# Norms, turns, row product and half of the first chain step laid between the eight weight pieces of a broadcast stage

**Profile.** The page is one execution under the profiler, slowest core; times in us unless marked ns, Lnnn a source line. Parts: engine busy times, 40 slices in busy tenths (PEclk is TensorE's granted clock), DMA queues, the critical chain, the costliest instruction groups (busy, mean ns, idle before and its releaser), DMA issues. The chain is left out here.

```text
span 1257.8 us, 15681 instructions; the slowest of 8 cores (1244.9 to 1257.8 us)
## 1 busy us (share of the span) xinstructions
PE 898.5 (71%) x5216; PEld 443.8 (35%) x5216; DVE 906.5 (72%) x1515; ACT 666.0 (53%) x1252; POOL 404.6 (32%) x378
## 2 busy tenths in 40 slices
PE   2787778886254667775889577788776686868957
PEld 0233333333121223322543223344434553326534
DVE  5557777677487778888888768978958697755650
ACT  3666554564365456764497455543655423754621
POOL 3522131221255235543565333300000005953800
PEclk9668778989577788997899889999877797988969
DMA  8100100000263020113841100001220002423500
GB/s 225 52 1 0 26 9 17 18 17 18 100 194 126 9 68 26 35 35 124 262 142 34 59 1 18 1 1 67 101 100 22 1 1 88 147 76 114 158 9 17
DMA packets 28683, 79.14 MB, mean 63 GB/s; under 512 B 6174, under 2 KB 7839, under 8 KB 24636
## 3 DMA queue, kind: packets, MB, share of 16 engines
q1 hardware_dynamic: 22188, 67.38, 16.9%
q10 hardware_dynamic: 6416, 10.76, 3.2%
HBM read 69.20 MB, written 0.52 MB: 55 GB/s over the span
## 5 line engine op out<-in xcount | busy, mean ns | idle before, releaser
L288 POOL TENSOR_SCALAR ss_below<-ss_unit 128x1024 uint8<-128x1024 f32 x256 | 291.0, 1137 | 481.1 <-PE psum L314 414.0
L311 PE MATMUL psum<-ss_stack,ss_minus 128*64 128x512 f16 x1024 | 239.6, 432 | 147.8 <-ACT ss_error L358 109.8
L394 DVE TENSOR_REDUCE ss_errors<-ss_error 128x16 f32<-128x1024 f32 x256 | 300.1, 1212 | 43.7 <-ACT ss_error L358 39.1
L358 ACT ACTIVATE ss_error<-psum 128x512 f32<-128x512 f32 x512 | 272.9, 607 | 72.2 <-PE psum L314 50.0
L314 PE MATMUL psum<-ss_below,ss_add 128*64 128x512 fp8e4 x1024 | 237.2, 426 | 0.0
L311 PEld LDWEIGHTS psum<-ss_stack,ss_minus 128*64 128x64 f16 x1024 | 70.2, 117 | 302.6 <-issue 236.1
L314 PEld LDWEIGHTS psum<-ss_below,ss_add 128*64 128x64 bf16 x1024 | 73.5, 120 | 31.0 <-issue 18.6
L2322 POOL CAST gq_ident<-ident 128x128 f16<-128x128 f32 x1 | 0.3, 289 | 229.7 <-POOLq L64 229.7
L776 PE MATMUL psum<-gat_probs_t,gat_feat 128*64 128x512 f32 (+1 forms) x128 | 58.6, 615 | 12.8 <-ACT gat_sum_t L888 12.8
L1873 DVE MAX8 th_top<-th_work 128x8 f32<-128x512 f32 x80 | 54.8, 686 | 0.1
L1875 DVE MATCH_REPLACE8 th_work<-th_top,th_work 128x512 f32<-128x512 f32 x80 | 54.1, 676 | 0.0
(11 more groups left out here) (461 smaller groups left out, 1839.5 us busy)
## 6 DMA issues: line engine op xcount, KB each, us to landing
ss_w<-in_w_quantised SPq DMA_DIRECT2D x16, 512.0 KB, 3.9
ss_stack<-ss_halves ACTq DMA_DIRECT2D x64, 128.0 KB, 2.4
bf_whole<-in_d_w SPq DMA_DIRECT2D x4, 1024.0 KB, 7.4
le_store<-in_d_w SPq DMA_DIRECT2D x4, 1024.0 KB
lw_wq<-in_Wq SPq DMA_DIRECT2D x4, 1024.0 KB, 8.2
out_weights<-in_Wo SPq DMA_DIRECT2D x4, 1024.0 KB, 6.5
ss_w<-in_w_quantised SPq DMA_DIRECT2D x4, 1024.0 KB, 4.9
ss_unit<-in_w_quantised SPq DMA_DIRECT2D x4, 1024.0 KB, 5.7
```

The costliest lines, as they stand in the source:

```text
L288: self.nc.gpsimd.tensor_scalar(self.below[:, n % self.RING, :], self.unit[:, g % self.UNITS, :], -1.0 / (FIRST + s), QMAX, ALU.mult, ALU.a ...
L311: nc.tensor.matmul(acc[half(row), :], self.minus[:], self.stack[:, g % self.UNITS, row, at], start=True, stop=False)
L358: self.nc.scalar.activation(self.error[:, n % self.ERRORS, k * 512:(k + 1) * 512], self.psum[:, self.bank_of[2 * n + k], :], ACT.Square, b ...
L394: nc.vector.tensor_reduce(self.errors[:, g % 2, :, s], self.blocks(self.error[:, n % self.ERRORS, :]), AX.X, ALU.add).then_inc(self.summed, 1)
```

**Old kernel.**

- time, median of three: 1264.35 us (1263.92 to 1270.85)
- profiled execution: 1259.6 us, span of its slowest core 1257.8 us
- spans of the eight cores: 1244.9 to 1257.8 us
- TensorE / VectorE / ScalarE / GpSimd busy: 71% / 72% / 53% / 32% of the span
- DMA: 79.14 MB, mean 63 GB/s
- the stage of the change: about 334 to 580 us of the span

**Reference program.**

```python
def _L0_ffn_ref(x, in_gamma, in_beta, agg_w, agg_b, ...):
    x_norm = layer_norm(x, in_gamma, in_beta)
    thought = x_norm[:, -1, :] @ agg_w + agg_b          # one row of 512
    for _ in range(4):
        t = layer_norm(thought, pn_gamma, pn_beta)
        t = gelu(t @ d1_w + d1_b)                       # 512 -> 2048
        thought = thought + (t @ d2_w + d2_b)           # 2048 -> 512
    broadcast = (thought @ bc_w + bc_b)[:, None, :]
    gate = sigmoid(x @ gate_w + gate_b)
    return layer_norm(x + gate * broadcast, out_gamma, out_beta)
...
# the second block's feed-forward part quantises its weights first:
for s in np.linspace(0.4, 1.0, 16):                     # per 64 values, keep the best s
    deq = clip(round(wb / (base * s)), -15, 15) * base * s
    err = sum((deq - wb) ** 2)
```

**Patch.** Every piece now has two places for other work, after three slots and after two more, sixteen places in all, counted by `at`. The two norms, the turns, the row product, the first state norm, the first `d1` product with its turn back and GELU, and the two rows of the gate product stand at such places. The first chain step keeps only its `d2` half, and its eight slots of the `d1` half are now among the pieces (40 in place of 32; 92 in the stage as before). `thought` and `normed` get a tile of their own, since their old place is a piece buffer. The sigmoid of the gate stands behind the copy of the first `d2` product. Functions such as `mean`, `inner`, `root`, `centre`, `hidden_sum` hold what the loops held before.

```diff
@@ -1062,11 +1062,12 @@
 
 
     STEPS = 4
-    PIECE_SLOTS, LAST_SLOTS = 4, 4
+    PIECE_SLOTS, LAST_SLOTS = (3, 2), 4
     D1_SLOTS, GELU_SLOTS, LOW_SLOTS, D2_SLOTS, ROW_SLOTS = 3, 2, 3, 3, 3
     BACK_SLOTS = GELU_SLOTS + LOW_SLOTS
     STEP_SLOTS = D1_SLOTS + BACK_SLOTS + D2_SLOTS + ROW_SLOTS
-    SLOTS = 2 * DC * PIECE_SLOTS + STEPS * STEP_SLOTS + LAST_SLOTS
+    IN_PIECES = 2 * DC * sum(PIECE_SLOTS)
+    SLOTS = IN_PIECES + STEPS * STEP_SLOTS - D1_SLOTS - BACK_SLOTS + LAST_SLOTS
     WAYS, WIDTH = 4, 32
...
-        thought = whole[1][0:1, 0:D]
-        normed = whole[1][0:1, D:2 * D]
+        line = st.sbuf("bf_line", [1, 2, D])
+        thought = line[:, 0, :]
+        normed = line[:, 1, :]
...
-                    search.slots(search.sp_slot, sp, PIECE_SLOTS)
+                    search.slots(search.sp_slot, sp, sum(PIECE_SLOTS))
                 sp.wait_ge(rows_mm, 1)
                 sp.dma_start(bc[:], w["bc_w"]).then_inc(bc_loaded, 16)
-                search.slots(search.sp_slot, sp, SLOTS - 2 * DC * PIECE_SLOTS)
+                search.slots(search.sp_slot, sp, SLOTS - IN_PIECES)
...
-                search.slots(search.pe_slot, pe, 2 * DC * PIECE_SLOTS)
-                pe.wait_ge(loaded, 16 * LOADS)
-                for t in range(OT):
...
-                turn(0)
-                pe.wait_ge(turned_ready, 1)
-                rows(turned, agg, DC)
-                turn(1)
...
+                for n in range(2 * DC):
+                    for half, count in enumerate(PIECE_SLOTS):
+                        search.slots(search.pe_slot, pe, count)
+                        at = 2 * n + half
+                        if at == 5:
+                            turn(0)
+                        if at == 6:
+                            pe.wait_ge(loaded, 16 * LOADS)
+                            pe.wait_ge(turned_ready, 1)
+                            rows(turned, agg, DC)
+                        if at == 8:
+                            turn(1)
+                        if at == 9:
+                            pe.wait_ge(filled, 1)
+                            mean(0)
+                        if at == 10:
+                            variance(0)
+                        if at == 12:
+                            pe.wait_ge(piece_low, DC)
+                            inner(0)
+                        if at == 13:
+                            turn_back(0)
+                        if at in (14, 15):
+                            gate_row(at - 14)
+
+                for s in range(STEPS):
+                    if s:
+                        mean(s)
+                        search.slots(search.pe_slot, pe, 1)
+                        variance(s)
+                        search.slots(search.pe_slot, pe, 1)
+                        inner(s)
+                        search.slots(search.pe_slot, pe, D1_SLOTS)
+                        turn_back(s)
+                        search.slots(search.pe_slot, pe, BACK_SLOTS)
+                    else:
+                        pe.wait_ge(piece_low, 2 * DC)
...
+                for n, (_, high, _) in enumerate(pieces):
+                    act.wait_ge(piece_loaded[n % 2], 16 * (n // 2 + 1))
+                    nc.scalar.activation(high, whole[n % 2][:], ACT.Copy).then_inc(piece_high, 1)
+                    for half, count in enumerate(PIECE_SLOTS):
+                        search.slots(search.act_slot, act, count)
+                        at = 2 * n + half
+                        if at == 3:
+                            root(0)
+                        if at == 4:
+                            root(1)
+                        if at == 11:
+                            root(2)
+                        if at == 12:
+                            copy_wide(0)
+                        if at == 14:
+                            gelu(0)
+                copy_wide(1)
+                for t in range(OT):
+                    act.wait_ge(gpre_ready, t + 1)
+                    nc.scalar.activation(gate[:, t, :], gate[:, t, :], ACT.Sigmoid).then_inc(gate_ready, 1)
+                search.slots(search.act_slot, act, D2_SLOTS)
+                for s in range(1, STEPS):
+                    search.slots(search.act_slot, act, 1)
+                    root(s + 2)
+                    search.slots(search.act_slot, act, ROW_SLOTS - 1)
+                    copy_wide(2 * s)
+                    search.slots(search.act_slot, act, D1_SLOTS)
+                    gelu(s)
+                    search.slots(search.act_slot, act, BACK_SLOTS)
+                    copy_wide(2 * s + 1)
+                    search.slots(search.act_slot, act, D2_SLOTS)
...
+                for n, (_, high, low) in enumerate(pieces):
+                    dve.wait_ge(piece_high, n + 1)
+                    nc.vector.tensor_tensor(low, whole[n % 2][:], high, ALU.subtract).then_inc(piece_low, 1)
+                    for half, count in enumerate(PIECE_SLOTS):
+                        search.slots(search.dve_slot, dve, count)
+                        at = 2 * n + half
+                        if at == 2:
+                            deviation1(x_last, 1e-5)
+                        if at == 3:
+                            norm1(0, thought, x_last)
+                            deviation1(thought, 1e-6)
+                        if at == 4:
+                            dve.wait_ge(loaded, 16 * LOADS)
+                            norm1(1, normed, thought)
+                            scaled(IN_G, IN_B)
+                        if at == 5:
+                            dve.wait_ge(turned_mm, 1)
+                            nc.vector.tensor_copy(turned[:], psum[:, SMALL, 0:DC]).then_inc(turned_ready, 1)
+                        if at == 7:
+                            dve.wait_ge(rows_mm, 1)
+                            nc.vector.tensor_tensor(normed, psum[0:1, SMALL, :], rows1[:, AGG_B, :],
+                                                    ALU.add).then_inc(normed_ready, 1)
+                        if at == 8:
+                            dve.wait_ge(filled, 1)
+                            dve.wait_ge(turned_mm, 2)
+                            nc.vector.tensor_copy(state[:], psum[:, SMALL, 0:DC]).then_inc(state_ready, 1)
+                        if at == 9:
+                            centre(0)
+                        if at == 10:
+                            spread_of(0)
+                        if at == 11:
+                            norm_state(0)
+                        if at == 13:
+                            hidden_sum(0)
+                        if at == 14:
+                            hidden_low(0)
+                dve.wait_ge(piece_low, 2 * DC)
+                for t in range(OT):
+                    dve.wait_ge(gate_mm, t + 1)
+                    nc.vector.tensor_tensor(gate[:, t, :], psum[:, GATE + t, :], rowsp[:, 0, :],
+                                            ALU.add).then_inc(gpre_ready, 1)
+                for s in range(STEPS):
+                    if s:
+                        centre(s)
+                        spread_of(s)
+                        norm_state(s)
+                        search.slots(search.dve_slot, dve, ROW_SLOTS + D1_SLOTS)
+                        hidden_sum(s)
+                        search.slots(search.dve_slot, dve, GELU_SLOTS)
+                        hidden_low(s)
+                        search.slots(search.dve_slot, dve, LOW_SLOTS)
+                    search.slots(search.dve_slot, dve, D2_SLOTS)
```

More of the change, by code:

```diff
@@ L1189, in _, with gate_row @@
             def _(pe):
-                search.slots(search.pe_slot, pe, 2 * DC * PIECE_SLOTS)
-                pe.wait_ge(loaded, 16 * LOADS)
-                for t in range(OT):
+                def gate_row(t):
                     for c in range(DC):
@@ L1222, in spread, with mean, variance @@
                     last.then_inc(wide_mm, 1)
-                for s in range(STEPS):
+                def mean(s):
                     pe.wait_ge(state_ready, s + 1)
-                    if s == 0:
-                        pe.wait_ge(filled, 1)
                     nc.tensor.matmul(psum[:, SMALL, 0:DC], minus_mean[:], state[:], start=True, stop=True).then_inc(mean_mm, 1)
-                    search.slots(search.pe_slot, pe, 1 if s else 0)
+                def variance(s):
                     pe.wait_ge(squares_ready, s + 1)
@@ L1232, in _, with inner, turn_back @@
                                      start=True, stop=True).then_inc(var_mm, 1)
-                    search.slots(search.pe_slot, pe, 1 if s else 0)
+                def inner(s):
                     pe.wait_ge(turned_ready, s + 2)
-                    if s == 0:
-                        pe.wait_ge(piece_low, 2 * DC)
                     spread(lambda way, c: turned_parts[:, c, :], lambda part, way, c: d1[part][:, c, way * D:(way + 1) * D])
-                    search.slots(search.pe_slot, pe, D1_SLOTS)
+                def turn_back(s):
                     pe.wait_ge(wide_copied, 2 * s + 1)
@@ L1242, in _ @@
```

(27 more changed lines are left out.)

**After the run.** Faster: a run takes 1.2% less time than it did.

The changed kernel took 1247.95 us (median of four runs, 1246.44 to 1297.17) against 1264.13 us of the kernel before, measured again beside it. The ratio is 0.9884, 95% interval 0.9845 to 0.9923, so about 15 us or 1.2% less. Some runs, with a lower granted clock on one die or both, are some per cent longer; the medians count them and the ratios leave them out.

The account below looks back on a forecast made before the run. VectorE was taken to set the pace in this stage; packing its 94.67 us of work more densely saves 10 to 15 us, loads and hand-overs count as nothing, so 1264.35 - 12 = 1252 us, range 1245 to 1262.

Parts of the forecast that it names:

- the hole behind the pieces: From 427 to 446 us, after the weight pieces: VectorE 47% busy, GpSimd idle, no search slot running; longest wait 5.04 us.
- The change removes no work.: In this stage the search slots stay 92 in all; eight move from the first chain step to the pieces.
- The gain reaches the end.: What follows the stage waits for it on the same engines, so 12 us less there gives 1252 us overall.
- The sum: From 341 to 465 us, VectorE's 94.67 us of work packs into 114 or 109 us; 12 us less was forecast.
- The density term: VectorE's busy share from 341 to 465 us: 83% as at the pieces saves 10 us, 87% saves 15.
- Better loads and costlier hand-overs cancel.: At the pieces, five slots hide part of ScalarE's 4.7 us waits; fixed hand-overs briefly starve the search; together taken as nothing.
- The way to the other side: About nine chain hand-overs each cost the search 2 us refilling accumulator banks: 18 us lost against 12 gained, about 1270 us.

**Why the prediction was right, and which of its steps were not.**

The main cause of the measured gain: a serial chain of small steps that used to run with no other work beside it now runs under the scale search. Before, VectorE, the engine that sets the pace, waited 13.4 us in that chain on core 1 of the profiled execution (9.6 in norms, turns and row product, 3.9 at the first half step), while GpSimd had nothing to do for 19 us. After, it waits at none of these places, and 3.8 us of new waits stand behind the pieces (0.8 for the gate product, 3.0 where the search starts again). A second, smaller cause stands beside it: VectorE's waits for weight pieces fell from 9.5 to 2.3 us on that core. The eight cores' median from the first weight piece to the end of chain step one fell from 130.0 to 111.0 us, and the rest of the kernel kept its length (678.3 and 677.7 us), so the time fell from 1264.13 to 1247.95 us.

- "In this stage VectorE sets the pace, and the hole behind the pieces is idle time that search work can fill." Right. Moving the norms, turns, row product, state norm and gate product alone between the pieces, with the half step left behind them, gives 112.9 us for that stretch and 1247.65 us in all. The half step with its eight slots gives the last 1.9 us. The gate product was not tried by itself, so its share of the 17.1 us is open.
- "The change removes no work." Right: VectorE has 1515 instructions and 907 us busy in both.
- "The gain reaches the end." Right for the median core. The slowest core gained 14.4 us in the stretch (130.4 to 115.9), since its VectorE waits 5.9 us before pieces (2.33 + 3.53) and 5.2 us for TensorE behind them (2.49 + 2.68), where core 1 waits 2.3 and 2.2. Its second gate row took 5.40 us at a granted clock of 0.68, against 3.70 at 1.00.
- The sum, 12 us by packing VectorE's 94.67 us of work at 83 to 87% busy. Too small; about 15 to 16 were measured. The density term was mis-sized: the stretch is now 90% busy. 83% was no property of interleaved search work; two waits for late weight pieces, 9.5 us together, were in it.
- "Better loads and costlier hand-overs cancel." This step failed on both sides, and they did not cancel. The loads: VectorE's waits for pieces fell from 9.5 to 2.3 us. They were late for another reason than I gave. It was not mainly that four slots are too short for a load; two piece loads stood in SyncE's list behind a load of the search that waits for VectorE. With only that order changed in the kernel before, the stretch took 122.4 us and the kernel 1253.48 us (ratio 0.9926, 0.9897 to 0.9956). With only five slots for each piece, and the chain unmoved, it was slower: 137.4 us, and 1273.13 us in all. The hand-overs: one of them, the first turn, stopped TensorE for 5.4 us and cost VectorE 1.0 us at the fifth piece (1.0 to 2.6 over the cores), and new waits of 3.8 us came behind the pieces. On core 1 that makes 8.3 us less waiting for late loads (9.5 to 1.2) against 4.8 us of new waits, a net of 3.5 us where the forecast had nothing. It is near the 3 us by which 12 fell short. That errors of this size left so little is in part luck.
- The way to the other side, hand-overs of 2 us each. It did not come, but it is real and is kept off by the placing: with TensorE's and ScalarE's hidden steps one place earlier, next to VectorE's, the stretch took 123.7 us and the kernel 1259.73 us. That is 12.7 us lost, where the forecast had named 18.

How the 19.0 us divide depends on the order in which one counts. With the loads put right first, the chain between the pieces is worth 11.4 us (122.4 to 111.0); with the loads late, 19.0, since the chain's work on VectorE then also fills the time in which a piece is awaited. On the medians the loads are worth 7.6 us before the change and nothing after it. The second figure has the clock in it: with both changes six of eight cores ran the second gate row at the lower clock, 5.4 us in place of 3.7, with the change alone two. Among cores at the full clock there, both changes together took 108.6 and 109.3 us and the change alone 110.1 to 112.8, so about 2 us of the loads remain. At least 11.4 us are thus the gain of the change itself.

What stays open: why the low clock fell on the second gate row on two cores of one kernel and on six of the other, and what a longer lead at the first turn would give. Neither was tried. The 1.3 us before the fifth piece that stays with its load on time is read from the rows as a hand-over: TensorE stood 5.67 us at the first turn for VectorE, and ScalarE 4.17 us behind it.

**What to carry to other kernels.**

A serial chain of small steps belongs under bulk work of the pacing engine, but each hidden step needs a lead: place the helper engines' half of a hand-over one block of bulk work after the pacing engine's half. Here the lead made 12.7 us of a gain of 19.0. One place was still too short at the first turn, where VectorE's half is a whole norm and TensorE stood 5.4 us for it. Before pricing such a change, look into the queue that issues loads: one load that waits for a semaphore holds all behind it, and the time it costs is shown at another engine, as a wait for a transfer. When two fixes fill the same idle time, measure them two by two; their gains did not add (7.6 and 19.0 made 19.0, or about 21 on the two cores where the clock stayed at its full level).

**What the runs showed of the hardware that I had not expected.**

- The granted clock of TensorE decides small remainders: the same eight f32 matmuls of a gate row took 3.70 us at a mean granted clock of 1.00 and 5.39 us at 0.68. With the loads put right in the changed kernel, this took back what had been gained there.
- A stop of TensorE of 4.5 to 7 us at a hidden step shows on VectorE at the next piece as a wait of 2.6 to 6.2 us for ScalarE, not as a wait for TensorE (steps without a lead, core 0).
- Two waits of SyncE for a load of the search, 6.8 and 20.7 us (27.5 together), cost VectorE 4.7 and 4.8 us through the piece loads that stood behind them in the list.
